# Attention over 64 key slots instead of 128, with the scores and the value products on small tiles of the array

## The chip, the cores and the metric

One core of one Trainium2 chip runs the whole program. The metric is the device time of one execution in microseconds. The kernel before takes 3732.73 us (median of 3 runs, 3732.47 to 3734.91).

## The reference, cut to what matters

The network is a small conditioning attention on 32 sequences of 128 tokens by 128 features, then six layers of a local attention and a gated feed-forward, and the input is added at the end. The change touches the local attention alone:

```python
for i in range(6):
    x = attn_layer(shift_tokens(x), Wqkv[i], q_scale[i], k_scale[i], Wo[i]) + x
    x = ffn_layer(shift_tokens(x), ln_g[i], ...) + x

def attn_layer(x, Wqkv, qs, ksc, Wo):          # 16 heads of 64
    q, k, v = split(x @ Wqkv)
    q, k = l2norm(q) * qs, l2norm(k) * ksc     # then rotary, with a scale and its inverse
    out = local_attention(q, k, v)             # windows of 32 queries
    return out @ Wo

def local_attention(q, k, v):                  # a window sees itself and the window before
    mask = (it < jb) | (it > jb + 32) | (jb == -1)
    sim = einsum('bhwie,bhwje->bhwij', bq, bk2) * 8.0
    attn = softmax(where(mask, -max, sim))
    return einsum('bhwij,bhwje->bhwie', attn, bv2)
```

So each window of 32 queries has at most 64 keys, and within them a query sees the 33 keys that end with its own.

## The kernel before, in words

The tokens of a sequence are the 128 partitions; a layer's attention goes through its 32 sequences one after another. Each engine has its own program, written out by hand as an ordered list of steps (`iteration`, one on each of PE L598, ACT L831, DVE L1121, POOL L1307). In one iteration an engine works on up to four sequences at four stages, `q[0]` to `q[3]`: a sequence is projected in `q[0]`, gets its transposes and scores in `q[1]`, its softmax and value products in `q[2]`, and its output product and norm in `q[3]`. Six iterations of a layer are written out at its start, three at its end, and a loop of two covers the rest. What lets a step begin is a semaphore wait in it; what comes next on an engine is fixed by its list.

The steps that the change and the prediction touch, with the buffers in PSUM (eight banks of 512 fp32 columns: two for projections, PJ; two for transposes of q and k, TR; two for scores, SC; one for transposed probabilities, PT; one for the attention output, OB):

- `project` (L508): six chunks of 512 columns, each three fp32r products, to PJ. ACT squares the q and k chunks (L790) and copies v (L802); DVE rotates the chunks from PJ (L1067) and sums the squares (L1075); POOL adds the rotated halves (L1290) and scales k with the inverse norms (L1296).
- `transpose_q`, `transpose_k` (L524, L532) and ACT's copies `copy_qT`, `copy_kT` (L778, L784): q and k with the head's 64 features on the partitions, two heads one above the other.
- `scores` (L540): half of the heads at a time. Each head is one product of 64 features by 128 queries by 128 keys, the even heads on the upper 64 rows of the array to one bank, the odd heads on the lower ones to the other: 8 products in a block, two blocks a sequence.
- `group_max` (L1087), for four groups of four heads: one custom instruction a head adds the mask to the scores, scales them with q's inverse norm, writes them to SBUF and takes the maximum.
- `exps` (L808): one exponential a head of 128 columns, with the sum of the row read out after each; `inverse_sum` (L1100) on DVE, `normalise` (L1302) on POOL, one pass of 512 columns a group.
- `transpose_prob` (L557), four products of 128x128 a group, and ACT's `copy_probT` (L815) for each of the four groups.
- `times_v` (L567): two blocks of 8 products, each head 128 keys by 64 features by 128 queries, on two column tiles of the array. DVE copies OB out after each block (`copy_oT`, L1104); `out_project` (L583) follows, then the residual and the norm.
- SP loads weights: `load_attn(l)` and `load_ffn(l)` (L348 to L352) wait for the layer before.

All line 365 instructions are made by the helper `mm`; the tiles tell them apart (`kT,qT` are the scores, `probT,v` the value products, `oT,wo` the output product). The conditioning stage at the start (to about 330 us) uses the same helper on packed tiles: `c_scores` (L406) and `c_shifted` (L428) on four row tiles, `c_times_v` (L442) on four column tiles.

Of the kernel before, what the change touches and what calls it, by code (L numbers as in the profile page):

```python
# [30 lines left out]
Seq = namedtuple("Seq", "it pos par place")  # L31
# [3 lines left out]
def build(nc, t):  # L35
# [11 lines left out]
    HG = 4  # L47
    assert D == 128 and N == 128 and H == 16 and DH == 64 and len(FCH) == 3

    with ExitStack() as ctx:  # L50
# [20 lines left out]
        maskf = sb("maskf", [128, 128])  # L71
# [17 lines left out]
        rnorm = sb("rnorm", [128, 32])  # L89
# [3 lines left out]
        v = sb("v", [128, 2, H, DH])  # L93
        held = sb("held", [1, 4])
        nmax = sb("nmax", [128, 4, HG])
        prob = sb("prob", [128, 4, HG, 128])
        probT = sb("probT", [128, 4, HG, 128])
        lsum = sb("lsum", [128, 4, HG])
        rl = sb("rl", [128, 4, HG])
# [40 lines left out]
        pT = probT  # L140
        spare4 = prob[:, :, :, :].rearrange("p a b c -> p (a b c)")
# [63 lines left out]
        max_done = [sem(f"max_done{g}") for g in range(4)]  # L205
        exp_done = [sem(f"exp_done{g}") for g in range(4)]
        rl_done = [sem(f"rl_done{g}") for g in range(4)]
        prob_done = [sem(f"prob_done{g}") for g in range(4)]
        probT_psum = [sem(f"probT_psum{g}") for g in range(4)]
        probT_done = [sem(f"probT_done{g}") for g in range(4)]  # L210
        av_done = [sem(f"av_done{i}") for i in range(2)]
# [74 lines left out]
        STAGES = 4  # L286

        def opening(base, n):
            return [Seq(base + (n - s), n - s, (n - s) % 2, n - s) if n >= s else None for s in range(STAGES)]

        def steady(a, n, side):
            return [Seq(a - s, None, (side - s) % 2, n - s) for s in range(STAGES)]

        def closing(base, n):
            return [Seq(base + (n - s), None, (n - s) % 2, n - s) if n - s < B else None for s in range(STAGES)]

# [15 lines left out]
        def _(sp):  # L312
            for dst, src in ((ident, "c_ident"), (maskf, "c_mask"), (hsel, "c_hsel")):
                sp.dma_start(dst[:, :], t[src]).then_inc(ld_const, 16)
# [12 lines left out]
            def load_attn(l):  # L327
                sp.dma_start(wqkv_raw.unsqueeze(1), t["Wqkv"][bass.ds(l, 1), :, :].rearrange("l p n -> p l n")).then_inc(ld_attn, 16)
                sp.dma_start(wo[:, :, :], t["Wo"][bass.ds(l, 1), :, :].rearrange("l (c p) n -> p (l c) n", p=128)).then_inc(ld_attn, 16)
                sp.dma_start(scl[:, 0:1, :], t["q_scale"][bass.ds(l, 1), :].unsqueeze(0).to_broadcast([128, 1, DH])).then_inc(ld_attn, 16)  # L330
                sp.dma_start(scl[:, 1:2, :], t["k_scale"][bass.ds(l, 1), :].unsqueeze(0).to_broadcast([128, 1, DH])).then_inc(ld_attn, 16)
# [16 lines left out]
            with sp.Fori(1, L) as l:  # L348
                sp.wait_ge(wo_done, l * B)
                load_attn(l)  # L350
                sp.wait_ge(ffn_done, l * NG * 2)
                load_ffn(l)  # L352
# [10 lines left out]
        def _(pe):  # L363
# [133 lines left out]
            pe.wait_ge(const_dve, 11)  # L497
# [42 lines left out]
            def scores(q, i):  # L540


                pe.wait_ge(qT_done[i], q.it + 1)
                pe.wait_ge(kT_done[i], q.it + 1)
                for side in range(2):
                    if i:
                        pe.wait_ge(max_done[side], q.it + 1)
                    elif later(q):
                        pe.wait_ge(max_done[2 + side], q.it)
                for k in range(HG):  # L550
                    for side in range(2):
                        r = slice(64 * side, 64 * side + 64)
                        last = mm(SC[side][:, k * 128:(k + 1) * 128], qT[r, 4 * i + k, :], kT[r, 4 * i + k, :])
                        if k == HG - 1:
                            last.then_inc(score_done, 1)

            def transpose_prob(q, g):  # L557
                pe.wait_ge(prob_done[g], q.it + 1)
                if g:
                    pe.wait_ge(probT_done[g - 1], q.it + 1)  # L560
                elif later(q):
                    pe.wait_ge(probT_done[3], q.it)
                for k in range(HG):
                    last = nc.tensor.transpose(PT[:, k * 128:(k + 1) * 128], prob[:, g, k, :], ident[:, :])  # L564
                last.then_inc(probT_psum[g], 1)

            def times_v(q, i):  # L567


                pe.wait_ge(probT_done[2 * i], q.it + 1)  # L570
                pe.wait_ge(probT_done[2 * i + 1], q.it + 1)
                pe.wait_ge(v_done[i], q.it + 1)
                if i:
                    pe.wait_ge(oT_done[0], q.it + 1)
                elif later(q):
                    pe.wait_ge(lv_done, q.it)
                for k in range(HG):
                    for side in range(2):
                        last = mm(OB[64 * side:64 * side + 64, k * 128:(k + 1) * 128], v[:, q.par, 8 * i + 2 * k + side, :],
                                  probT[:, 2 * i + side, k, :])  # L580
                last.then_inc(av_done[i], 1)
# [16 lines left out]
            def iteration(q, first_up=None):  # L598
                if q[3]:
                    times_v(q[3], 1)  # L600
# [3 lines left out]
                if q[1]:  # L604
                    project(q[1], 4)
                if q[2]:
                    transpose_prob(q[2], 0)
                if q[0]:
                    project(q[0], 0)
                if q[3]:  # L610
                    out_project(q[3])
                if q[0]:
                    project(q[0], 2)
                if q[1]:
                    transpose_q(q[1], 1)
                if q[3]:
                    norm_mean(q[3])
                if q[2]:
                    transpose_prob(q[2], 1)
                if q[1]:  # L620
                    transpose_k(q[1], 0)
                if q[0]:
                    project(q[0], 1)
                if q[3]:
                    norm_var(q[3])
                if q[1]:
                    scores(q[1], 0)
                if q[2]:
                    transpose_prob(q[2], 2)
                if q[0]:  # L630
                    project(q[0], 3)
                if q[1]:
                    transpose_k(q[1], 1)
                if q[2]:
                    times_v(q[2], 0)
                if q[0]:
                    transpose_q(q[0], 0)
                if q[2]:
                    transpose_prob(q[2], 3)
                if q[1]:  # L640
                    scores(q[1], 1)
                if q[0]:
                    project(q[0], 5)
# [811 lines left out]
```

## Time and profile before

| | |
|---|---|
| median of 3 runs | 3732.73 us |
| the profiled execution: time, span | 3736.04 us, 3733.8 us |
| busy: PE, DVE, ACT, POOL | 3538.1, 3225.2, 3120.4, 2498.5 us |
| granted TensorE clock, mean | 0.981 |
| HBM read, written | 23.19 MB, 2.10 MB |

PE is TensorE's matmuls and PEld its weight loads, which overlap them; DVE is VectorE, ACT ScalarE, POOL GpSimd, SP the engine that issues the DMAs. An fp32 product shows as two matmuls, each with its weight load; a transpose, an fp32r and a bf16 product show as one. In a row of a timeline the second number is the time from the first start to the last end, and since matmuls are pipelined, it reaches past the next group's start; the time that a group costs the queue is the distance of the starts. A mean duration of a matmul or a weight load likewise holds its way through the array.

### The profile page before, as it was taken

The numbers are of one execution on the slowest core, as the hardware profiler recorded it, in microseconds if no ns is written. First come the engines' busy times: TensorE is split into PE (matmuls) and PEld (weight loads), VectorE is DVE, ScalarE is ACT, GpSimd is POOL, SyncE is SP. The second block draws the span as 40 slices with busy tenths as digits, with TensorE's granted clock in tenths as the row PEclk, the third lists the DMA queues.
The fourth block names the chain that finished last, engine by engine and source line by source line (L and its number), as shares of the span: only waits on it lengthen the run. The fifth ranks groups of instructions, "written<-read, shape, count | busy, mean of one in ns | idle before, by whom it ended". The sixth has DMA issues, their size and how long they took to land.

```text
span 3733.8 us, 107155 instructions
## 1 busy us (share of the span) xinstructions
PE 3538.1 (95%) x32150; PEld 2903.0 (78%) x32150; DVE 3225.2 (86%) x11410; ACT 3120.4 (84%) x10429; POOL 2498.5 (67%) x2608
## 2 busy tenths in 40 slices
PE   7998999988999988999988999998999998999997
PEld 6776888866888876888876888876888875888885
DVE  5777999978999978999978999978999988999986
ACT  3446999976999976999986999985999985999993
POOL 1004888864888864888864888864888874888870
PEclk9999999999999999999999999999999998999998
DMA  1000000000000000000000000000000000000001
GB/s 54 15 14 1 1 0 0 0 24 7 1 0 0 0 24 7 1 0 0 0 24 7 1 0 0 0 12 19 1 0 0 0 0 30 2 0 0 0 0 46
DMA packets 29681, 27.29 MB, mean 7 GB/s; under 512 B 5454, under 2 KB 26956, under 8 KB 28748
## 3 DMA queue, kind: packets, MB, share of 16 engines
q1 hardware_dynamic: 29516, 25.30, 2.2%
q8 instruction: 78, 1.28, 0.1%
q14 instruction: 87, 0.71, 0.1%
HBM read 23.19 MB, written 2.10 MB: 7 GB/s over the span
## 4 chain that ended last, share of the span: by engine, by line
PE 80%; ACT 4%; DVE 4%; issue 3%; POOL 1%; DMA 0%; DVEq 0%; ACTq 0%; POOLq 0%; SPq 0%
PE bank L365 61%; PE bank L521 9%; PE bank L564 9%; ACT prob L811 2%; DVE resid L1190 1%; DVE hid_raw L1167 1%; ACT gate L878 1%; POOL region L1300 1%; DVE xr L1180 1%; DVE region L1073 0%; DVE xn L1185 0%; ACT region L794 0%; ACT hid L887 0%; ACT v L806 0%; DMA region<-in_x 0%
## 5 line engine op out<-in xcount | busy, mean ns | idle before, releaser
L811 ACT ACTIVATE prob<-prob,nmax 128x128 f32<-128x128 f32 x3072 | 1194.8, 396 | 2.9 <-DVE nmax L1096 2.9
L1294 POOL TENSOR_TENSOR region<-region 128x512 f32<-128x512 f32 x768 | 986.3, 1285 | 312.0 <-DVE region L1073 215.9
L365 PE MATMUL bank<-wqkv,xs 128*128 128x512 f32 x3456 | 1103.5, 429 | 35.7 <-issue 15.8
L1073 DVE TENSOR_TENSOR region<-bank,tab 128x1024 f32<-128x1024 f32 x768 | 917.2, 1213 | 28.0 <-ACT region L794 18.5
L1304 POOL TENSOR_TENSOR prob<-prob,rl 128x512 f32<-128x512 f32 x768 | 800.2, 1042 | 159.1 <-DVE rl L1102 157.7
L1096 DVE CUSTOM_DVE_ANT_0 prob<-bank,maskf,rnorm 128x128 f32<-128x128 f32 x3072 | 880.0, 347 | 14.1 <-issue 14.1
L365 PEld LDWEIGHTS bank<-wqkv,xs 128*128 128x128 f32 x3456 | 572.7, 192 | 177.8 <-issue 78.6
L1300 POOL TENSOR_TENSOR region<-region,rnorm 128x512 f32<-128x512 f32 x384 | 401.1, 1045 | 298.7 <-ACT rnorm L800 298.7
L811 ACT ACTIVATION_READ_ACCUMULATOR prob<-prob,nmax 128x1 f32 x3072 | 593.5, 193 | 0.0
L794 ACT ACTIVATE region<-bank 128x512 f32<-128x512 f32 x768 | 455.9, 594 | 80.3 <-PE bank L365 55.1
L1079 DVE TENSOR_REDUCE ss<-region 128x8 f32<-128x512 f32 x768 | 520.8, 679 | 0.0
L521 PE MATMUL bank<-ident,region 128*128 128x128 f32 x3072 | 472.9, 277 | 9.2 <-POOL region L1300 8.8
L564 PE MATMUL bank<-ident,prob 128*128 128x128 f32 x3072 | 470.2, 276 | 5.4 <-ACT probT L819 4.0
L365 PE MATMUL bank<-kT,qT 64*128 64x128 f32 x6144 | 446.2, 285 | 10.0 <-DVE nmax L1096 7.4
L819 ACT COPY probT<-bank 128x512 f32<-128x512 f32 x768 | 446.6, 582 | 8.6 <-PE bank L564 8.6
L521 PEld LDWEIGHTS bank<-ident,region 128*128 128x128 f32 x3072 | 362.5, 141 | 96.3 <-issue 31.8
L365 PEld LDWEIGHTS bank<-kT,qT 64*128 64x128 f32 x6144 | 373.4, 187 | 69.2 <-issue 48.2
L365 PE MATMUL bank<-probT,v 128*64 128x128 f32 x6144 | 420.2, 279 | 4.8 <-issue 4.3
L365 PEld LDWEIGHTS bank<-probT,v 128*64 128x64 f32 x6144 | 327.8, 136 | 104.4 <-issue 104.4
L564 PEld LDWEIGHTS bank<-ident,prob 128*128 128x128 f32 x3072 | 354.7, 141 | 60.5 <-issue 10.2
L365 PEld LDWEIGHTS bank<-oT,wo 128*128 128x128 f32 x3072 | 372.3, 192 | 18.8 <-issue 3.0
L365 PE MATMUL bank<-oT,wo 128*128 128x128 f32 x3072 | 374.8, 275 | 1.7 <-DVE oT L1108 1.7
(112 smaller groups left out, 4678.9 us busy)
## 6 DMA issues: line engine op xcount, KB each, us to landing
region<-in_Wqkv SPq DMA_DIRECT2D x6, 1536.0 KB, 6.4
wo<-in_Wo SPq DMA_DIRECT2D x6, 512.0 KB, 7.0
xin<-in_x SPq DMA_DIRECT2D x32, 64.0 KB, 1.8
xin<-in_fside SPq DMA_DIRECT2D x32, 64.0 KB, 1.9
out<-region SPq DMA_DIRECT2D x8, 256.0 KB, 2.3
w_raw<-in_W SPq DMA_DIRECT2D x6, 341.0 KB
w_raw<-in_W SPq DMA_DIRECT2D x6, 128.0 KB
w_raw<-in_W SPq DMA_DIRECT2D x6, 42.5 KB
```

Of the source, the lines that this page charges most:

```text
L365: return nc.tensor.matmul(out, lhsT, rhs, start=start, stop=stop, skip_group_check=not group)
L521: last = nc.tensor.transpose(to[:, k * 128:(k + 1) * 128], uv[:, c, 0, k * 128:(k + 1) * 128], ident[:, :])
L564: last = nc.tensor.transpose(PT[:, k * 128:(k + 1) * 128], prob[:, g, k, :], ident[:, :])
L794: nc.scalar.activation(sq[:, c, :], PJ[(2, 0, 3, 1).index(c) % 2][:, :], ACT.Square).then_inc(sq_done[c], 1)
L811: last = nc.scalar.activation(prob[:, g, k, :], prob[:, g, k, :], ACT.Exp, bias=nmax[:, g, k:k + 1], scale=-1.0, accum_out=lsum[:, g, k:k ...
L819: nc.scalar.copy(probT[:, g, :, :].rearrange("p a b -> p (a b)"), PT[:, :]).then_inc(probT_done[g], 1)
L1073: nc.vector.tensor_tensor(uv[:, c, :, :].rearrange("p a (h d) -> p a h d", h=8), x, tb, ALU.mult).then_inc(rot_done[c], 1)
L1079: nc.vector.tensor_reduce(ss[:, 8 * c:8 * c + 8], sq[:, c, :].rearrange("p (h d) -> p h d", h=8), AX.X, ALU.add).then_inc(ss_done[c], 1)
L1096: last = nc.vector.tensor_tensor_reduce(prob[:, g, k, :], SC[g % 2][:, k * 128:(k + 1) * 128], maskf[:, :], rnorm[:, h:h + 1], -3.0 * NEG, ...
L1294: nc.gpsimd.tensor_tensor(u, u, w[:, :, ::-1, :], ALU.add).then_inc(add_done[c], 1)
L1300: nc.gpsimd.tensor_tensor(u, u, rnorm[:, 16 + 8 * i:24 + 8 * i].unsqueeze(2).to_broadcast([128, 8, DH]), ALU.mult).then_inc(knorm_done[i], 1)
L1304: nc.gpsimd.tensor_tensor(prob[:, g, :, :], prob[:, g, :, :], rl[:, g, :].unsqueeze(2).to_broadcast([128, HG, 128]), ALU.mult).then_inc(pr ...
```

## The change

Only the keys that a window of queries can see are kept: 64 key slots a query instead of 128 keys. Queries 0 to 63 have the slots 0 to 63, queries 64 to 95 the keys 32 to 95, and queries 96 to 127 the keys 64 to 127.

- Scores: one block a sequence. A bf16 product of the identity with the mask puts the mask into both banks; then each head is four products of 64 features by 32 queries by 64 slots, on 64x32 tiles, that add to it. All eight even heads fill one bank, all odd heads the other.
- Softmax of the even heads: DVE takes the maximum of the whole bank, multiplies it with the inverse norms, and ACT makes eight exponentials of 64 columns straight from PSUM, with sums. Softmax of the odd heads: DVE takes the maximum, subtracts it into SBUF, POOL scales by the inverse norms, ACT makes one exponential of 512 columns, and DVE sums it.
- Two normalisations, two groups of four transposes (two heads in one 128x128 transpose) and two copies of the transposed probabilities, in place of four each.
- Value products: one block a sequence, on 64x64 tiles, to OB and PT side by side; three windows of queries a head. The window's 64 values must lie on the right half of the partitions, so SP copies shifted values `vw` from `v` with four DMAs a sequence. A bf16 product of 64 columns into OB stands ahead of the block. DVE's two copies of the output follow the block.
- The order lists of all engines are rewritten; PE's and ACT's begin their iteration with another sequence, so there are four closing iterations. `rnorm` has two buffers. `wo` is loaded with four DMAs in another order of heads. The conditioning stage's buffers that lay in `prob` and `probT` lie in `xb`.

The core of the diff:

```diff
+    SL = 64
+    WIN = ((0, 64, 0), (64, 32, 32), (96, 32, 64))
+    PARTS = ((0, 0), (32, 0), (64, 32), (96, 64))
...
+            def shift_values(l):
+                with sp.Fori(0, B // 2) as j:
+                    for side in range(2):
+                        it = sp.snap(l * B + j * 2 + side)
+                        sp.wait_ge(v_done[0], it + 1)
+                        sp.wait_ge(v_done[1], it + 1)
+                        sp.dma_start(vw[0:64, side, 1, :, :], v[64:128, side, 0, :, :]).then_inc(vw_done[side], 16)
...
+            with sp.Fori(0, L - 1) as l:
+                shift_values(l)
+                sp.wait_ge(wo_done, l * B + B)
+                load_attn(l + 1)
...
+            def scores(q):
+                for i in range(2):
+                    pe.wait_ge(qT_done[i], q.it + 1)
+                    pe.wait_ge(kT_done[i], q.it + 1)
+                    if later(q):
+                        pe.wait_ge((exp_done[0], sub_done)[i], q.it)
                 for side in range(2):
+                    mm(SC[side][:, :], ident_b[:, :], mask[:, :].unsqueeze(1).to_broadcast([128, 8, SL]), group=False)
+                for p in range(8):
+                    for a, b in PARTS:
+                        for side in range(2):
+                            r = slice(64 * side, 64 * side + 64)
+                            last = mm(SC[side][a:a + 32, p * SL:(p + 1) * SL], qT[r, p, a:a + 32], kT[r, p, b:b + SL], start=False, group=False)
+                last.then_inc(score_done, 1)
...
+            def times_v(q):
+                for i in range(2):
+                    pe.wait_ge(probT_done[i], q.it + 1)
+                    pe.wait_ge(v_done[i], q.it + 1)
+                pe.wait_ge(vw_done[q.par], q.half * 64 + 64)
+                if later(q):
                     pe.wait_ge(lv_done, q.it)
+                mm(OB[:, 0:SL], ident_b[:, :], mask[:, :])
+                for k in range(4):
+                    for w, (a, n, _) in enumerate(WIN):
+                        for t in range(2):
+                            for side in range(2):
+                                last = mm((OB, PT)[t][64 * side:64 * side + 64, k * 128 + a:k * 128 + a + n], values(q.par, t, 2 * k + side, w),
+                                          probT[64 * t:64 * t + 64, 4 * side + k, a:a + n])
+                last.then_inc(av_done, 1)
...
+            def exps(q, i):
+                if i:
+                    act.wait_ge(scaled_done, q.it + 1)
+                    last = nc.scalar.activation(prob[:, i, :, :], prob[:, i, :, :], ACT.Exp)
+                else:
+                    act.wait_ge(bias_done, q.it + 1)
...
+                    for p in range(8):
+                        last = nc.scalar.activation(prob[:, i, p, :], SC[i][:, p * SL:(p + 1) * SL], ACT.Exp, bias=nbias[:, p:p + 1],
+                                                    scale=rnorm[:, q.par, 2 * p + i:2 * p + i + 1], accum_out=lsum[:, i, p:p + 1])
...
+            def bank_max(q, i):
...
+                nc.vector.tensor_reduce(nmax[:, i, :], SC[i][:, :].rearrange("p (k n) -> p k n", k=8), AX.X, ALU.max,
+                                        negate=True).then_inc(max_done[i], 1)
+            def subtract_max(q, i):
...
+                nc.vector.tensor_tensor(prob[:, i, :, :], SC[i][:, :].rearrange("p (k n) -> p k n", k=8),
+                                        nmax[:, i, :].unsqueeze(2).to_broadcast([128, 8, SL]), ALU.add).then_inc(sub_done, 1)
```

The new order lists, in words, with A the sequence that is projected, B, C and D those one, two and three before it. PE: project B4, output product D, project A0, transpose q of B (second half), norm mean D, project A2, transpose probabilities C (first), transpose k of B (first), norm variance D, project A1, transpose k of B (second), project A3, transpose probabilities C (second), scores B, transpose q of A (first), value products C, project A5. DVE: squares B1, both output copies D, subtract maximum C, squares B2 and B3, reciprocal C, clamp B, residual D, sum of probabilities C, norm subtract D, reciprocal C, rotations and squares of A, maximum and bias of B's even heads, maximum of its odd heads. POOL: add B1, split of A's input with add B3 between, scale C, normalise C, scale k of B twice, normalise C, add A0, wait for the norm's square root of D, add A2, write the norm.

## Rows read from the trace of the kernel before

**Rows 1.** The page's parts 1 (busy time) and 4 (chain by engine).
```profile
PE 3538.1 (95%) x32150; PEld 2903.0 (78%) x32150; DVE 3225.2 (86%) x11410; ACT 3120.4 (84%) x10429; POOL 2498.5 (67%) x2608
...
PE 80%; ACT 4%; DVE 4%; issue 3%; POOL 1%; DMA 0%; DVEq 0%; ACTq 0%; POOLq 0%; SPq 0%
```
**Rows 2.** Busy time by engine (instructions), clock and DMA in one attention period.
```profile
700.88:715.90 15.02, 15.02 (x135) 12.63 (x134) 13.75 (x55) 14.44 (x52) 12.29 (x14) 1.00 0.00 0
```
**Rows 3.** PE's timeline in that period: start, duration, line, tiles, shapes, count.
```profile
700.88 1.16 PE L365 MATMUL bank<-kT,qT 64*128 64x128 f32 x16
701.98 0.65 PE L564 MATMUL bank<-ident,prob 128*128 128x128 f32 x4
...
703.69 1.09 PE L365 MATMUL bank<-probT,v 128*64 128x128 f32 x16
704.72 0.66 PE L521 MATMUL bank<-ident,region 128*128 128x128 f32 x4
...
710.69 1.95 PE L365 MATMUL bank<-oT,wo 128*128 128x128 f32 x16
712.39 0.93 PE L365 MATMUL bank<-wqkv,xs 128*128 128x512 f32 x3
713.16 0.60 PE L521 MATMUL bank<-ident,region 128*128 128x128 f32 x4
713.60 0.45 PE L365 MATMUL bank<-resid,mean_w 128*128 x2
713.89 0.60 PE L564 MATMUL bank<-ident,prob 128*128 128x128 f32 x4
714.32 0.60 PE L521 MATMUL bank<-ident,region 128*128 128x128 f32 x4
```
**Rows 4.** PE in the conditioning stage: packed blocks, one stretch's count, one group's mean.
```profile
172.33 1.08 PE L365 MATMUL bank<-probT,prob 128*32 128x128 f32 x32
173.23 1.06 PE L365 MATMUL bank<-probT,gate 128*32 128x128 f32 x32
...
172.32:172.35 0.03, 0.02 (x4) 1.00 0.00 0
...
178.53 0.40 PE L365 MATMUL bank<-mrow,ones_row 1*128 1x512 bf16 x4
178.75 1.04 PE L365 MATMUL bank<-xr,hid_raw 32*128 32x512 f32 x8
...
L365 PE MATMUL bank<-xr,hid_raw 32*128 32x512 f32 x256 | 34.1, 601 | 0.0
```
**Rows 5.** Weight loads of 128 and of 64 columns: groups, busy us, mean ns.
```profile
L365 PEld LDWEIGHTS bank<-kT,qT 64*128 64x128 f32 x6144 | 373.4, 187 | 69.2 <-issue 48.2
L365 PEld LDWEIGHTS bank<-probT,v 128*64 128x64 f32 x6144 | 327.8, 136 | 104.4 <-issue 104.4
```
**Rows 6.** ACT's timeline: from one group's first exponential to the next group's.
```profile
704.40 0.42 ACT L811 ACTIVATE prob<-prob,nmax 128x128 f32<-128x128 f32 x1
...
705.95 0.57 ACT L819 COPY probT<-bank 128x512 f32<-128x512 f32 x1
706.42 0.41 ACT L811 ACTIVATE prob<-prob,nmax 128x128 f32<-128x128 f32 x1
```
**Rows 7.** DVE's timeline: two groups of maxima, then sums, a copy and a rotation.
```profile
702.68 0.35 DVE L1096 CUSTOM_DVE_ANT_0 prob<-bank,maskf,rnorm 128x128 f32<-128x128 f32 x1
...
704.86 0.68 DVE L1079 TENSOR_REDUCE ss<-region 128x8 f32<-128x512 f32 x1
705.46 0.68 DVE L1108 COPY oT<-bank 128x512 f32<-128x512 f32 x1
706.05 1.22 DVE L1073 TENSOR_TENSOR region<-bank,tab 128x1024 f32<-128x1024 f32 x1
```
**Rows 8.** POOL's normalisations over the whole span: busy us, mean ns.
```profile
L1304 POOL TENSOR_TENSOR prob<-prob,rl 128x512 f32<-128x512 f32 x768 | 800.2, 1042 | 159.1 <-DVE rl L1102 157.7
```
**Rows 9.** A DMA of 512 KB: issues, KB each, us to landing.
```profile
wo<-in_Wo SPq DMA_DIRECT2D x6, 512.0 KB, 7.0
```

More of the change, by code:

```diff
@@ L29 @@
 EXP_LN = "natural_log_exp_and_others"
-Seq = namedtuple("Seq", "it pos par place")
+Seq = namedtuple("Seq", "it pos par place half")
 Cond = namedtuple("Cond", "n pos par half")
@@ L281, in heads, with opening, steady, closing @@
             return [8 * (g // 2) + 2 * k + g % 2 for k in range(HG)]
[L286 to L295, printed above, removed]
+        STAGES = 5
+        def opening(l, n):
+            return [Seq(l * B + (n - s), n - s, (n - s) % 2, n - s, l * (B // 2) + (n - s) // 2) if n >= s else None for s in range(STAGES)]
+        def steady(a, n, side, half):
+            return [Seq(a - s, None, (side - s) % 2, n - s, half + (side - s) // 2) for s in range(STAGES)]
+        def closing(l, n):
+            return [Seq(l * B + (n - s), None, (n - s) % 2, n - s, l * (B // 2) + (n - s) // 2) if n - s < B else None for s in range(STAGES)]
         TURNS = 3
@@ L669, in _ @@
                         n = pe.snap(j * 2 + side)
-                        iteration(steady(pe.snap(base + n), n, side))
-                for n in range(B, B + 3):
-                    iteration(closing(base, n), l if n == 34 else None)
+                        iteration(steady(pe.snap(base + n), n, side, pe.snap(l * (B // 2) + j)))
+                for n in range(B, B + 4):
+                    iteration(closing(l, n), l if n == 34 else None)
                 k0 = l * NG
@@ L900, in _ @@
                         n = act.snap(j * 2 + side)
-                        iteration(steady(act.snap(base + n), n, side))
-                for n in range(B, B + 3):
+                        iteration(steady(act.snap(base + n), n, side, act.snap(l * (B // 2) + j)))
+                for n in range(B, B + 4):
                     if n == 34:
@@ L1205, in _ @@
                         n = dve.snap(j * 2 + side)
-                        iteration(steady(dve.snap(base + n), n, side))
-                for n in range(B, B + 3):
+                        iteration(steady(dve.snap(base + n), n, side, dve.snap(l * (B // 2) + j)))
+                for n in range(B, B + 4):
                     if n == 33:
@@ L1310, in iteration @@
                 if q[1]:
-                    add(q[1], 2)
+                    add(q[1], 1)
                 if q[0]:
```

431 lines of the change are left out of this document (209 added, 222 removed).

## The prediction

> **What bounds the kernel now.** I read the page first: PE is busy for 95% of the span and carries 80% of the chain that ended last [rows 1]. The reader sees a TensorE-bound kernel, but a share of the whole span says nothing of which stage a change buys from, so I next took one steady stretch of the attention stage, from one first block of scores to the next one. It lasts 15.02 us, PE is busy for all of it at a granted clock of 1.00 (the 2.4 GHz level), and ACT is at 14.44, DVE at 13.75 and POOL at 12.29 [rows 2]. Attention runs 6 x 32 = 192 such periods, 2884 us in all. So a period is the sum of PE's instructions, ACT is only 0.6 us behind, and a saving on PE counts just as far as the other engines can follow.
>
> Then PE's instructions in order of time, where the start of one group to the start of the next is what the group costs the queue [rows 3]. Scores: 700.88 to 701.98, 1.10 us for half of the heads, so 2.20 a period. Attention times values: 703.69 to 704.72, 1.03, so 2.06. One transpose of four probability tiles: 713.89 to 714.32, 0.43, four times.
>
> **PE, part by part.** Untouched work: 15.02 - 2.20 - 2.06 - two of the four transposes (0.86) = 9.90 us. The two new blocks are what must be priced.
>
> Each fp32 matrix product is two instruction pairs (weights, matmul): 16 for 8 products in the old scores. The new scores are 8 x 4 x 2 = 64 products, 128 pairs of 64 columns; the new value product is 4 x 3 x 2 x 2 = 48 products, 96 pairs of 64 or 32 columns. Pair for pair that is 224 in place of 64, so all depends on how many run at once. No row has 64x32 or 64x64 tiles or fewer than 128 columns in a packed block. The nearest are the conditioning stage's packed blocks. Four column tiles: 32 pairs of 128 columns take 172.33 to 173.23, 0.90 us, eight rounds of four at 0.112 [rows 4]. Four row tiles with 512 columns: 1.04 us for two rounds, less 0.60 for one matmul from start to end, is 0.44 a round [rows 4]. Four times the columns, four times the round: a round costs its columns, about 0.86 ns each, whichever way the array is cut. That gives 0.055 for 64 columns. Two things may stop it. The starts: four matmuls start within 0.027 us [rows 4], so eight need 0.054, which just fits. The weights: loading 128 columns takes 187 ns and 64 takes 136 [rows 5], 0.8 ns a column, so 64 columns need 0.051 beside the matmul before. I take 0.057 for every round, the 32-column ones too (their weights still have 64 columns); the ends are 0.030 for those if weights don't bind, and 0.112 if nothing gets shorter.
>
> Scores: 16 rounds of eight x 0.057 = 0.91; two mask products of 512 bf16 columns, each at 0.22 (178.53 to 178.75, four row tiles side by side [rows 4]; one alone can't be shorter) = 0.43; entering and leaving the tile mode as today, 1.10 - 8 x 0.112 = 0.20. Together 1.55 against 2.20. Values: 24 rounds of four x 0.057 = 1.37, entering and leaving 1.03 - 8 x 0.112 = 0.14, the small mask product 0.05: 1.56 against 2.06. The period's PE work becomes 9.90 + 1.55 + 1.56 = 13.01 us.
>
> A rule speaks against this. The four starts within 0.027 us, about 7 ns each, are what I go by; yet over the whole 32 pairs the row gives 28 ns a pair. The Trainium skill, "TensorE: Matmul & The Clock Gate", Part 1, says that matmuls never start less than about 25 ns apart however few columns they have. By it the period would be an estimated 9.90 + 0.5 for the mask products + 224 x 0.025 = about 16.0 us instead of 13.0; the trace disagrees where four tiles start together, and no row here shows it for a longer burst of short matmuls.
>
> **The other engines.** ACT: sixteen exponentials go, four in 704.40 to 705.95 = 1.55, so 6.20 [rows 6]; two of four probability copies go, 705.95 to 706.42 = 0.47 each. Eight exponentials of 64 columns with their sums come, between half and all of 0.39; I take 0.34, 2.72, as the fixed part shows in the 0.39; and one of 512 columns, at a copy's 0.47. ACT: 14.44 - 6.20 - 0.94 + 2.72 + 0.47 = 10.5. DVE: four group maxima go, two of them 702.68 to 704.86 = 2.18, so 4.36 [rows 7] (two reciprocals go and a tiny product and its like come, which I set against each other); four passes over 512 columns come (two bank maxima, the subtraction, the sum of probabilities), each like 704.86 to 705.46 = 0.60: 13.75 - 4.36 + 2.40 = 11.8. POOL: four normalisations at 1042 ns [rows 8] become two and one scaling: 12.29 - 1.04 = 11.25. None reaches 13.
>
> **Waits.** Now both copies of the attention output follow one value block, since the block fills both banks together: two copies at 0.60 stand before the output product, where PE has two projections (0.77 each, 712.39 to 713.16 [rows 3]) to put in between. 1.20 plus two hand-overs of about 0.2 is near 1.54: I add 0.1. On SP the loop of value shifts now stands ahead of the next layer's weights: four DMAs of 128 KB a sequence behind both value copies. Today one DMA of 512 KB lands in 7.0 us [rows 9], and the shifted values, 512 KB too, are wanted a whole period later, so it costs nothing; without that cover a period would get up to those 7 us, and a quarter of it at least. SP's other work in the stage, the next layer's weights, waits for the stage's end in any case; three more DMAs there and two constants are nothing beside it.
>
> There is also a ring through PE and DVE. Scores, then maximum, tiny product, maximum, sum of squares and two copies on DVE (0.60 + 0.1 + 0.60 + 0.60 + 1.20 = 3.1), output product 1.70, projection 0.77, transpose 0.44, mean 0.29, a subtraction over 128 columns and a reciprocal 0.4 (less than one pass), one rotation 1.2, two projections 1.54, two transposes 0.9, scores 1.55: 11.9 us of work [rows 3, 7], with four changes of engine in it. At 0.1 to 0.3 us each that is 12.3 to 13.1, just under PE's sum. Two bounds this close don't hide in one another, so I put another 0.3 on. Period: 13.01 + 0.1 + 0.3 = 13.4 us, 1.62 less, x 192 = -311 us. At each layer's end the last sequence passes subtraction, scaling, sum and a second copy one after another, 0.6 + 1.04 + 0.6 + 0.6 = about 3 us at most: +18.
>
> **The sum.** The profiled execution took 3736.0 us; 3736 - 311 + 18 = 3443. The median of the runs is 3.3 less: 3440 us.
>
> **Rivals.**
> 1. *The instruction stream becomes the bound (slower).* If pairs can't follow one another faster than the 28 ns of the 32-pair row [rows 4], 224 pairs take 6.3 us, the period 9.90 + 6.3 + 0.5 for the masks = 16.7, and the kernel 3733 + 1.68 x 192 = 4055. The point that decides is (15.02 - 9.90 - 0.82) / 224 = 19 ns a pair; below it there is a gain. For it: no row holds a longer burst at less than 28. Against it: starts come in bunches of four with a gap after them, so it is the tiles, not the stream, that are late there. Chance 0.13, of which 0.05 is for a floor a little lower. By the skill's rule above, taken as that floor, it would be an estimated 3733 + 0.98 x 192 = about 3920.
> 2. *Rounds stay at 0.112 (the tiles don't get shorter with fewer columns).* Scores 0.43 + 16 x 0.112 + 0.20 = 2.42, values 0.05 + 24 x 0.112 + 0.14 = 2.88, period 15.2, with the layer ends about 3785. Against it: the 512-column round. Chance 0.06.
> 3. *The ring of waits takes over.* With hand-overs of 0.5 us, or PE's pairs at 12 ns, the period is 13.9 to 14.4: 3530 to 3640, still faster. For it: DVE's order has fewer things to do while it waits. Chance 0.16.
> 4. *The PE saving is there, but another engine's order eats it all* (POOL stands before the last adds until the norm's square root is there; its 11.25 us have the least freedom). Then no change, 3725 to 3745: chance 0.02.
>
> My forecast has 0.63. Its own range is 3350 (32-column rounds at 0.030 and no slip: period 13.0) to 3530. The stated range goes on through rival 3, to 3700, and leaves out rivals 1, 2 and 4, about 0.2. A measurement of this kernel tells about 0.2% from no change: faster 0.79, same 0.02, slower 0.19.
>
> **What would show it.** In the changed kernel's steady stretch: a period near 13.4 us with PE still busy nearly throughout; the score block about 1.5 us with 128 matmuls, the value block about 1.6 with 97; ACT near 10.5, DVE near 11.8, POOL near 11.2. PE idle ahead of the output product, put down to DVE's copy, would show the ring. I am wrong if the score block takes over 3 us with evenly spaced starts (rival 1), if blocks of eight start every 0.11 us (rival 2), or if PE shows over 1 us of waits a period (rival 3).

## The result, and the profile after

The changed kernel takes 3635.41 us (median; 3627.63 to 3639.69), the kernel before 3733.82 beside it (3732.47 to 3735.6; four runs each): a ratio of 0.9734, 95% interval 0.9717 to 0.9751. The forecast was 3440 us. The sign was right, and a third of the gain came. The time lies in the stated range, in the stretch of rival 3. The profiled execution took 3627.63 us, with a span of 3625.8.

The page's parts 1 and 4 of the kernel after, beside [rows 1]:

```profile
PE 3261.3 (90%) x61910; PEld 2644.8 (73%) x61910; DVE 3105.4 (86%) x5076; ACT 2541.0 (70%) x7165; POOL 2310.5 (64%) x2416
...
PE 59%; DVE 14%; issue 12%; ACT 2%; POOL 2%; DVEq 1%; DMA 0%; ACTq 0%; POOLq 0%; SPq 0%
```

PE's share of the chain fell from 80% to 59%. Two things took its place: DVE with 14%, and "issue" with 12%, time in which an engine waits for nothing that the profile shows. One steady period, from mask product to mask product (columns as in [rows 2]: PE, PEld, DVE, ACT, POOL, then the clock, the DMA share and GB/s), and PE's timeline in it, as in [rows 3]; the square bracket is the idle time ahead of a group and what ended it:

```profile
703.44:717.66 14.22, 13.44 (x291) 11.15 (x289) 13.22 (x22) 11.45 (x35) 11.35 (x12) 1.00 0.15 37
```
```profile
703.44 0.59 PE L396 MATMUL bank<-mask,ident_b 128*128 128x512 bf16 x2
703.96 1.48 PE L396 MATMUL bank<-kT,qT 64*32 64x64 f32 x128
705.38 0.66 PE L552 MATMUL bank<-ident,region 128*128 128x128 f32 x4
705.87 0.19 PE L396 MATMUL bank<-mask,ident_b 128*128 128x64 bf16 x1
...
707.52 1.67 PE L396 MATMUL bank<-wqkv,xs 128*128 128x512 f32 x6
709.97 2.02 PE L396 MATMUL bank<-oT,wo 128*128 128x128 f32 x16 [0.78 <-DVE oT L1167]
711.75 0.95 PE L396 MATMUL bank<-wqkv,xs 128*128 128x512 f32 x3
```

The period fell from 15.02 to 14.22 us: 13.44 us of PE's work and a wait of 0.78 for DVE's copies ahead of the output product. From start to start the scores with their mask cost 1.94 us (703.44 to 705.38), the values 1.65 (705.87 to 707.52). What DVE did before those copies, and what POOL did meanwhile:

```profile
705.48 0.69 DVE L1133 TENSOR_REDUCE nmax<-bank 128x8 f32<-128x512 f32 x1 [0.43 <-PE bank L396]
706.21 1.22 DVE L1143 TENSOR_TENSOR nbias<-nmax,rnorm 128x8 f32<-128x8 f32 x1
707.36 0.68 DVE L1133 TENSOR_REDUCE nmax<-bank 128x8 f32<-128x512 f32 x1
707.96 0.67 DVE L1121 TENSOR_REDUCE ss<-region 128x8 f32<-128x512 f32 x1
708.55 1.27 DVE L1167 COPY oT<-bank 128x512 f32<-128x512 f32 x2
```
```profile
706.12 1.28 POOL L1347 TENSOR_TENSOR region<-region 128x512 f32<-128x512 f32 x1
```

The tiny product `nbias = nmax * rnorm`, eight elements a partition, takes 1.22 us, as long as a rotation over 1024. It begins 0.09 us after POOL's sum and ends with it, at about 707.4. All of them over the run: minimum, median and maximum in ns, then the first and the last start:

```profile
L1143 DVE TENSOR_TENSOR nbias<-nmax,rnorm x192: 166/1222/1289, 332.3 to 3521.9; 128x8 f32<-128x8 f32 x192
```

So it can be done in 166 ns. Set against POOL's instructions one by one, the trace says when: 182 of the 192 begin while one of POOL's sums (`region<-region`) runs, take 0.77 to 1.29 us, and end 21 to 32 ns after that sum. The six that meet no POOL instruction take 166 to 168 ns. The Trainium skill, "SBUF — State Buffer", section "Who interferes with whom", says that a VectorE instruction with two SBUF inputs contends with a GpSimd instruction that reads SBUF, because its second input comes through a read interface that both engines share; that the lock on the shared ports is exclusive; and that a VectorE instruction with at most one SBUF input, outside the modes that use two ports, doesn't contend. The prediction didn't look at that rule; the rows above agree with it (1.22 us, up to the end of POOL's sum), and the first runs test it.

### The profile page after: what moved, and what is told of

Its sections match the earlier page's. It is cut to its first block, busy times and chain, and to the rows that moved or that the text cites. A ratio compares the mean times of both kernels' runs of the same rounds, so it can differ in the third digit from the quotient of the medians.

```text
span 3625.8 us, 157634 instructions
## 1 busy us (share of the span) xinstructions
PE 3261.3 (90%) x61910; PEld 2644.8 (73%) x61910; DVE 3105.4 (86%) x5076; ACT 2541.0 (70%) x7165; POOL 2310.5 (64%) x2416
## 3 DMA queue, kind: packets, MB, share of 16 engines
q8 instruction: 138, 2.26, 0.3%
## 4 chain that ended last, share of the span: by engine, by line
PE 59%; DVE 14%; issue 12%; ACT 2%; POOL 2%; DVEq 1%; DMA 0%; ACTq 0%; POOLq 0%; SPq 0%
PE bank L396 47%; PE bank L552 7%; DVE oT L1167 6%; PE bank L597 4%; DVE nmax L1133 4%; DVE hid_raw L1220 1%; DVE resid L1243 1%; POOL region L1347 1%; ACT gate L918 1%; ACT hid L927 1%; ACT prob L857 1%; DVE region L1115 0%; DVEq L1256 0%; POOL prob L1365 0%; DVE xr L1233 0%
## 5 line engine op out<-in xcount | busy, mean ns | idle before, releaser
L857 ACT ACTIVATE prob<-bank,nbias,rnorm 128x64 f32<-128x64 f32 x1536 | 597.7, 409 | 155.8 <-DVE nbias L1143 155.8
L396 PE MATMUL bank<-oT,wo 128*128 128x128 f32 x3072 | 392.5, 282 | 122.5 <-DVE oT L1167 122.5
L1365 POOL TENSOR_TENSOR prob<-prob,rl 128x512 f32<-128x512 f32 x384 | 403.7, 1051 | 59.4 <-DVE rl L1161 59.4
L817 ACT COPY qT<-bank 128x512 f32<-128x512 f32 x384 | 224.4, 584 | 241.6 <-PE bank L552 241.6
L1133 DVE TENSOR_REDUCE nmax<-bank 128x8 f32<-128x512 f32 x384 | 263.0, 685 | 117.7 <-PE bank L396 117.7
L396 PE MATMUL bank<-probT,vw 64*64 64x32 f32 (+1 forms) x12288 | 314.5, 218 | 27.6 <-issue 27.5
L396 PE MATMUL bank<-probT,v 64*64 64x64 f32 (+1 forms) x6144 | 315.8, 228 | 9.2 <-issue 9.2
L857 ACT ACTIVATION_READ_ACCUMULATOR prob<-bank,nbias,rnorm 128x1 f32 x1536 | 319.6, 208 | 0.0
L396 PEld LDWEIGHTS bank<-kT,qT 64*32 64x32 f32 x24576 | 254.0, 105 | 89.4 <-issue 89.4
L396 PEld LDWEIGHTS bank<-probT,vw 64*64 64x64 f32 x12288 | 289.1, 136 | 31.0 <-issue 31.0
L396 PE MATMUL bank<-kT,qT 64*32 64x64 f32 x24576 | 286.5, 225 | 6.5 <-issue 6.3
```

Source lines behind the costliest of these rows:

```text
L396: return nc.tensor.matmul(out, lhsT, rhs, start=start, stop=stop, skip_group_check=not group)
L817: nc.scalar.copy(qT[:, 4 * i:4 * i + 4, :].rearrange("p a b -> p (a b)"), TR[0][:, :]).then_inc(qT_done[i], 1)
L857: last = nc.scalar.activation(prob[:, i, p, :], SC[i][:, p * SL:(p + 1) * SL], ACT.Exp, bias=nbias[:, p:p + 1], scale=rnorm[:, q.par, 2 * ...
L1133: nc.vector.tensor_reduce(nmax[:, i, :], SC[i][:, :].rearrange("p (k n) -> p k n", k=8), AX.X, ALU.max, negate=True).then_inc(max_done[i], 1)
L1365: nc.gpsimd.tensor_tensor(h, h, rl[:, i, :].unsqueeze(2).to_broadcast([128, 8, SL]), ALU.mult).then_inc(prob_done[i], 1)
```

## Experiments

Times are medians of four runs unless said otherwise, with the ratio to the kernel before and its 95% interval. **First set: the tiny product.**

**One input from PSUM.** On the kernel after the change:

```diff
-nc.vector.tensor_tensor(nbias[:, :], nmax[:, i, :], rnorm[...], ALU.mult)
+nc.vector.scalar_tensor_tensor(out=nbias[:, :], in0=SC[i][...][:, 0, :], scalar=0.0,
+                               in1=rnorm[...], op0=ALU.mult, op1=ALU.add)
...
```

> The product of the negated maxima and the norms is replaced by an instruction of the same shape (128x8 out), on the same engine, in the same place and with the same waits, whose first input is one column per head of the score bank in PSUM, times 0.0, plus the norms; only the norms still come from SBUF. Left out: the maxima no longer enter the even heads' exponential. **Port theory**: the product was slow (median 1.222 us in the kernel after the change) because both its inputs lie in SBUF and GpSimd reads SBUF at that moment; with one input in PSUM it takes about 0.2 us, both oT copies are done before the output product's turn, its wait of 0.78 us falls below 0.1, the period goes from 14.22 to 13.4 to 13.6 us and the time to 3470 to 3520 us. **Rival** (the product waits for the result of the instruction ahead of it, or reads its strided norms slowly): it stays at 1.0 to 1.3 us, the period at 14.2 and the time at 3625 to 3645 us.

Measured: 3520.39 us (0.9421, 0.9406 to 0.9437).

```profile
L1143 DVE SCALAR_TENSOR_TENSOR nbias<-bank,rnorm x192: 165/166/169, 331.7 to 3414.0; 128x8 f32<-128x8 f32 x192
...
701.20:714.64 13.44, 13.44 (x291) 11.17 (x289) 12.28 (x22) 11.39 (x35) 11.32 (x12) 1.00 0.16 39
```

All 192 take 165 to 169 ns, the period is 13.44 us, and PE is busy for all of it. **Its control, the same instruction with the SBUF row** (`in0=nmax[:, i, :]`):

> The control of the run with the PSUM input: the same instruction (first input times 0.0 plus the norms), whose first input is now the row of maxima in SBUF, so that both inputs lie in SBUF again. Left out: the maxima don't enter the even heads' exponential. **Port theory**: median back at 1.0 to 1.3 us and the time at 3620 to 3645 us. **Rival** (the kind of instruction, and not the place of its input, made the difference): 0.17 us as with the PSUM input, and 3510 to 3525 us.

Measured, one run: 3631.21 us.

```profile
L1143 DVE SCALAR_TENSOR_TENSOR nbias<-nmax,rnorm x192: 166/1216/1225, 332.4 to 3525.3; 128x8 f32<-128x8 f32 x192
```

The place of one input is the whole difference: 1.05 us an instruction, some 111 us a run. The wait for the maxima and the strided read of the norms, which both kernels share, are out as causes. That the maxima have only just been written differs between the two; the run with eight scalars below reads them as freshly and isn't slow.

**The product on GpSimd.** `max_bias` leaves DVE's list and stands at the end of POOL's:

```diff
                 if q[3]:
                     norm_write(q[3])
+                if q[1]:
+                    max_bias(q[1], 0)
```

> The product is given to GpSimd, at the end of its list (behind the write of the normalised activations), and leaves VectorE's. All results are kept. **Port theory**: on GpSimd the product can't collide with GpSimd's own reads; it takes 0.1 to 0.4 us, VectorE is free 1.2 us earlier for the copies, the output product's wait falls below 0.1 us, the period goes to 13.4 to 13.6 us and the time to 3470 to 3530 us. **Rival** (GpSimd's list is a ring of its own, in which the product waits for the maxima and delays the sums behind it): GpSimd idles ahead of the product, the chunk-wise sums come later, and the time stays above 3580 us.

Measured: 3515.68 us (0.9414, 0.9398 to 0.943). Below, a line of the form "PE bank <- DVE oT" gives PE's waits for that tile: us in all, how many, and the longest.

```profile
L1351 POOL TENSOR_TENSOR nbias<-nmax,rnorm x192: 203/204/207, 331.6 to 3403.2; 128x8 f32<-128x8 f32 x192
...
699.26:712.70 13.44, 13.44 (x291) 11.16 (x289) 12.10 (x21) 11.40 (x35) 11.58 (x13) 1.00 0.16 39
...
PE bank L396 <- DVE oT L1159: 8.9, 6, 1.5
```

The same wait in the kernel after the change:

```profile
PE bank L396 <- DVE oT L1167: 122.5, 155, 1.5
```

PE's wait for the copies was 122.5 us in 155 periods; 8.9 us in 6 is left, one at each layer's end. Moving the product gives back 3635.41 - 3515.68 = 119.7 us.

**Eight scalar products in its place.**

```diff
+for p in range(8):
+    last = nc.vector.tensor_scalar(nbias[:, p:p + 1], nmax[:, i, p:p + 1], rnorm[:, q.par, 2*p+i:2*p+i+1], None, ALU.mult)
...
```

> On the kernel after the change, the product is written as eight of VectorE's products of a 128x1 column by a scalar per partition, in the same place; all results are kept. Each has one tensor in SBUF, and its scalar lies in SBUF too. **If a scalar doesn't count as a second input** they follow each other at 0.06 to 0.11 us (the pitch of the small reciprocals and clamps is 0.11), 0.5 to 0.9 us in all; the output product's wait falls to 0.1 to 0.5 us and the time to 3520 to 3590 us. **If it counts**, the first waits for GpSimd as the product did, the eight take 1.6 us or more, and the time rises to 3680 us or more.

Measured: 3609.61 us (0.9668, 0.9652 to 0.9684).

```profile
L1144 DVE TENSOR_SCALAR nbias<-nmax,rnorm x1536: 199/204/217, 332.2 to 3500.9; 128x1 f32<-128x1 f32 x192
...
701.91 1.06 DVE L1144 TENSOR_SCALAR nbias<-nmax,rnorm 128x1 f32<-128x1 f32 x8
702.88 0.68 DVE L1133 TENSOR_REDUCE nmax<-bank 128x8 f32<-128x512 f32 x1
```

A scalar doesn't count as a second input: none of 1536 waited (217 ns at most). But eight take 0.97 us from start to start, 0.12 each and just over the pitch that I allowed, so only 0.18 us of the 1.15 is won, and the time is 20 us above the expected stretch.

**The copies ahead of the second maxima.** The product stays slow; in DVE's list the two `copy_oT` come next, then `bank_max(., 1)` and `sum_squares(., 1)`.

> VectorE's list alone is reordered: the slow product stays where it is, and the two oT copies follow it at once, ahead of the second bank's maxima and of the sums of squares of chunk 1, which go behind them. **Ring theory** (the product costs time only because the copies for the output product are queued behind it): the product stays at about 1.2 us, yet the output product's wait falls from 0.78 to under 0.2 us and the time to 3490 to 3560 us; the upper part of that stretch is for the odd heads, whose subtraction, scaling and second transposes come 0.1 us later against a PE that is 0.78 us earlier. **Rival** (TensorE would wait for the next thing in the ring just as long, whatever comes first): the wait moves to the second transposes of the weights or to the scores, and the time stays above 3600 us.

Measured: 3672.15 us (0.983, 0.9813 to 0.9846): 37 us slower than the change itself, as the rival had it, though the wait moved to another place than the rival named.

```profile
705.60:719.85 14.25, 13.88 (x292) 11.23 (x289) 13.28 (x22) 11.29 (x35) 11.36 (x12) 1.00 0.15 37
```
```profile
711.34 2.02 PE L396 MATMUL bank<-oT,wo 128*128 128x128 f32 x16
713.45 0.93 PE L396 MATMUL bank<-wqkv,xs 128*128 128x512 f32 x3
714.22 0.60 PE L552 MATMUL bank<-ident,region 128*128 128x128 f32 x4
715.11 0.48 PE L396 MATMUL bank<-resid,mean_w 128*128 x2 [0.29 <-DVE resid L1172]
```

The wait ahead of the output product is gone, and the period is the same (14.25 us for 14.22). The output product now takes 2.11 us to its successor, where 1.78 is usual (the second copy is late), and the mean comes 0.89 after the transposes in place of 0.44, behind the residual sum, which stands on DVE behind the passes that were put off. So this new order only moved the wait. The 37 us are lost at the layers' ends: the six openings took 606.3 us in place of 590.3, and the six closings 368.5 in place of 340.6. Here and below an opening runs from a layer's first projection to its fifth output product, a closing from the 28th output product to the last.

**Second set: the score block**, which costs 1.42 us without its mask, with the product on DVE or on GpSimd. From here on the runs stand on the version with the product on GpSimd, where PE never waits in the steady stretch, unless another is named.

**Two halves of 64 products, with the transposes of q between them:**

```diff
 for p in range(8):
+    if p == 4 and between:
+        transpose_q(between, 0)
     for a, b in PARTS:
```

> On the version with the product on GpSimd (3515.68 us, period 13.44 us, TensorE never waiting): the 128 score products are cut in two halves of 64, and the four transposes of q that followed them stand between. **Supply theory** (the score block runs at about 7 ns a product as long as it has instructions in hand, then at the rate at which they come, 10 ns): the second half starts fast again; a half takes about 0.55 to 0.65 us, both 1.15 to 1.3 us where the block took 1.42; the period falls to 13.2 to 13.35 us and the time to 3475 to 3500 us. **Rival** (products on these tiles hinder each other, however they come): both halves together keep 1.4 us, the period stays at 13.4 to 13.5 and the time at 3510 to 3525 us.

Measured: 3604.21 us (0.9656, 0.964 to 0.9672), and both theories failed. The two halves, each up to the start of the next group:

```profile
701.16:701.94 0.78, 0.78 (x65) 0.69 (x64) 0.78 (x1) 0.75 (x3) 0.27 (x1) 1.00 0.00 0
702.53:703.52 0.99, 0.86 (x65) 0.72 (x65) 0.10 (x1) 0.04 (x1) 0.83 (x2) 1.00 0.00 0
```

0.78 + 0.99 = 1.77 us against 1.42. The cut adds two changes between small tiles and the whole array, which is the likely cause of the 0.35 us; no run separates it. The period grew by more, to 14.03 us in the next one, for which the transposes between the halves (0.59 us where they took 0.49) account in part.

**Half the columns moved:** `kT[r, p, b:b + 32]` into 32 columns of the bank.

> On the version with the product on GpSimd: each of the 128 score products moves 32 key columns in place of 64; its 32 weight columns, its tile and its number stay. Left out: the scores of the upper 32 key slots of each query, which keep the mask's value alone. **Load theory** (behind the first 32 products the block runs at 16.7 ns a product on each of the two halves of the rows, whatever is moved, because the weights of one half are brought in one after the other): the block keeps 1.3 to 1.42 us, the period 13.3 to 13.45, the time 3500 to 3520 us. **Column theory** (it runs at the pace of the columns moved through eight tiles): the block falls to 0.7 to 1.0 us, the period to 12.8 to 13.1, and the time below 3460 us.

Measured, one run: 3499.99 us, period 13.25. The score block's first 32 products and the whole of it (us, PE busy, products in brackets), for the version on GpSimd and then with half the columns:

```profile
699.78:700.04 0.26, 0.26 (x33) 0.26 (x33) 0.26 (x1) 0.23 (x2) 0.00 (x0) 1.00 0.00 0
...
699.78:701.20 1.42, 1.42 (x129) 1.32 (x129) 1.10 (x1) 0.89 (x3) 0.90 (x1) 1.00 0.00 0
```
```profile
710.46:710.63 0.17, 0.17 (x33) 0.17 (x33) 0.17 (x1) 0.14 (x2) 0.00 (x0) 1.00 0.00 0
...
sum 1.22, PE 1.22 PEld 1.18 DVE 1.09 ACT 0.88 POOL 0.71; mean PE 0.30 PEld 0.29 DVE 0.27 ACT 0.22 POOL 0.18
```

(A count takes in a product still under way from before.) The first 32 products start faster with half the columns: 0.17 us in place of 0.26. But a pause follows, and by the trace the 33rd starts 0.24 us after the first in place of 0.27. The other 96 take 1.05 us (1.22 - 0.17) in place of 1.16 (1.42 - 0.26), although half as much is moved. In the trace the starts of the 96 form two interleaved series, read here as the two halves of the rows, and each goes at 16.7 ns with 64 columns and with 32; what the two kernels share there is the number of pairs and their 32 weight columns. With 64 columns there are two stretches more in which only one series goes on. So the load theory's pace holds behind the first 32, and the faster start and the missing stretches are why the block (1.22 us) and the period came out just under that theory's stretch. Whether it is the weights' loading or the pairs' arrival that sets 16.7 ns these two runs don't tell apart.

**Third set: the layers' ends.** In the periods written out ahead of a layer's loop and behind it PE stops inside a block and waits for no semaphore that the profile shows. The kernel after, layer 1, opening:

```profile
908.55 0.46 PE L396 MATMUL bank<-kT,qT 64*32 64x64 f32 x31 [1.26 <-issue]
...
912.40 0.24 PE L396 MATMUL bank<-probT,vw 64*64 64x32 f32 x1 [1.27 <-issue]
```

No such gap stands inside the old kernel's score and value blocks. What ends these gaps can be read from the trace's DMA records: in the kernel after, each of the 38 gaps of over 0.5 us in such a block ends 1.2 to 1.6 us after a packet of the instruction queue has landed, although the run has only 138 packets. It is the same for all 41 gaps with the product on GpSimd, and for all in the three runs below. So in these gaps PE waits for its code. PE's waits put down to issue, and the instruction queue (packets, MB), before and after the change:

```profile
PE bank L365 <- issue: 22.1, 17, 3.3
q8 instruction: 78, 1.28, 0.1%
```
```profile
PE bank L396 <- issue: 63.5, 57, 3.3
q8 instruction: 138, 2.26, 0.3%
```

**Eight periods written out in place of six**, in PE's program alone (`range(8)`, the loop from `Fori(4, ...)`), on the kernel after:

> Only TensorE's program is changed: eight periods of each layer are written out ahead of its loop in place of six; the instructions, their order and their waits are the same. **Code theory** (TensorE stands still in written-out periods because the many short score and value products need more instructions than are brought in time): periods seven and eight of each layer show gaps of about 1 us that end in no wait, each takes 1 to 1.5 us longer than the period of the loop, and the run is longer by 6 layers x 2 x 1 to 1.3 us, so 3645 to 3655 us. **Rival** (the opening periods are slow because the pipeline is filling): periods seven and eight take the loop's 14.2 us, and the time stays within 3627 to 3640 us.

Measured: 3650.32 us (0.9776, 0.9758 to 0.9794).

```profile
PE bank L396 <- issue: 71.2, 63, 3.2
...
PE bank L552 <- issue: 6.3, 6, 1.1
...
q8 instruction: 163, 2.67, 0.3%
```

The time is as the code theory had it, 15 us more, with 25 packets more for 12 periods and issue waits up from 63.5 to 77.5 us. Its way there was only in part: the two periods took about 14.6 and 14.9 us for the loop's 14.2, some 6 us in all over six layers. The rest lies at the other end of the layers, where the six closings took 361.2 us for 340.6. The second layer's closing in this run, and the same in the kernel after; the last three columns are the granted clock, the DMA share and GB/s:

```profile
1290.57:1350.20 59.63, 50.90 (x988) 0.91 0.12 28
```
```profile
1285.27:1341.61 56.34, 48.22 (x988) 0.97 0.12 30
```

**Four written out**, on the version on GpSimd (`range(4)`, `Fori(2, ...)`):

> On the version with the product on GpSimd, TensorE's program alone is changed: four periods of each layer are written out ahead of its loop in place of six, and the loop runs from period four; instructions, order and waits are the same. **Code theory**: two written-out periods with their gaps go, so that the run with eight of them is turned round (it cost 15 us): 3495 to 3507 us. **Rival** (the pipeline's filling makes the opening slow, or the loop's first pass then has the gaps of the periods removed): 3511 to 3520 us.

Measured: 3519.0 us (0.9431, 0.9414 to 0.9448): no gain, though packets fell to 108 and issue waits from 67.9 us to 57.2 (51.5 and 5.7, at two lines). All six openings together took 569.4 us in place of 580.2, and the six closings 362.7 in place of 345.1. One closing of this run, stretch by stretch (us, PE busy, granted clock, DMA share, GB/s):

```profile
1282.00:1284.00 2.00, 1.38 (x103) 1.00 0.03 8
1284.00:1286.00 2.00, 0.44 (x27) 1.00 0.00 0
1286.00:1288.00 2.00, 1.91 (x97) 0.85 0.03 8
1288.00:1290.00 2.00, 0.45 (x2) 0.50 0.00 0
...
1302.00:1304.00 2.00, 2.00 (x6) 0.50 0.00 0
1304.00:1306.00 2.00, 2.00 (x9) 0.89 0.03 8
```

Inside the score block PE stands still for 2.09 us, to 1285.5; from between 1286 and 1288 the granted clock is 0.50, the 1.2 GHz level, where it was 1.00, and it stays there until 1304, some 17 us. All six closings have one such gap, of 1.54 to 2.09 us. In five the clock fell within 4 us of its end, and they took 60.5 to 61.2 us. In the fifth layer it didn't (a gap of 1.85 us, a mean clock of 0.97), and that closing took 58.3. So such a gap can cost twice, itself and the work behind it at half the clock; that the gap alone brings the clock down isn't shown. Why the gap fell there with this length of code and not with the other stays open.

**One written-out period less at either end**: PE's loop runs over periods 5 to 32.

```diff
-for n in range(6): iteration(opening(l, n))
-with pe.Fori(3, B // 2) as j:
-    for side in range(2):
-        n = pe.snap(j * 2 + side)
+for n in range(5): iteration(opening(l, n))
+with pe.Fori(2, B // 2) as j:
+    for side in (1, 0):
+        n = pe.snap(j * 2 + 2 - side)
...
-for n in range(B, B + 4):
+for n in range(B + 1, B + 4):
```

> On the version with the product on GpSimd, TensorE's program alone: its loop runs over periods 5 to 32 of a layer in place of 6 to 31, so that one written-out period goes from the opening and one from the closing; instructions, order and waits are the same. **Code theory**: about 25 code packets less (138 to about 113) and one gap of about 1 us less at either end of a layer, 3500 to 3510 us. **Rival** (the run with four periods written out: the gaps go, and the same time is lost elsewhere): 3512 to 3522 us.

Measured: **3492.33 us (0.9354, 0.9338 to 0.9369)**, the fastest here, 143 us below the change and 8 us better than expected.

```profile
PE bank L396 <- issue: 47.6, 43, 3.1
...
q8 instruction: 108, 1.77, 0.2%
```

The six closings, in the version on GpSimd and then in this run (us, PE busy, PE's mean):

```profile
sum 345.06, PE 301.19; mean PE 50.20
```
```profile
sum 330.15, PE 291.90; mean PE 48.65
```

Issue waits fell by 20 us and the time by 23. Most of that lies in the closings, 15 us: the two gaps that each of them had (11 us in all) are gone, and the clock is at 0.91 to 1.00 where it was 0.86 to 0.97. The six openings took 578.7 us in place of 580.2, although the gaps in their blocks shrank from 34 to 23 us; what took the place of those stays open. The Trainium skill, "Runtime: NRT & Kernel Launch", section "Instruction fetch mechanics", has code come in blocks of 16 KiB and calls the cost of going from one to the next mostly hidden. The size fits (2.26 MB in 138 packets is 16.4 KB); "hidden" doesn't in a block of short products, where these gaps are about 1 us (47.6 us in 43 here).

## Why the prediction was wrong

**Right:** the bound. PE's sum sets the period wherever no ring exceeds it: 13.44 us with the product moved, 13.4 forecast. Kept work 9.85 us (13.44 - 1.94 - 1.65) for 9.90. Values 1.65 for 1.56: less 0.12 for the mask product and the 0.14 of the ends, 24 rounds of 0.058 on average, 64 columns and 32 taken together. ACT 11.45 for 10.5 and DVE 13.22 for 11.8 were low, the latter by the slow product above all; POOL 11.35 for 11.25. The shifted values cost nothing that a wait shows. Rivals 1 and 2 are out: 128 pairs take 1.42 us, 11 ns each, so these blocks show no floor of 25 ns, and the rounds did shrink.

**The step that failed: "a tiny product and its like come, which I set against each other".** I priced the product by its size, at 0.1 us, and put that into the ring. It took 1.22 us, because both its inputs lie in SBUF while POOL reads there. By the rows of the steady period the ring is 1.94 us of scores, 4.59 from their end to the output product (DVE's steps with a change of engine at either end, 705.38 to 709.97), and 7.69 of PE's own list from there to the next scores (709.97 to 717.66): 14.22 in all, the period. With the product at 0.17 it would be an estimated 13.2, below PE's sum of 13.44, and with the product quick or moved the period was indeed 13.44. This one term is 119.7 of the 195 us that were missed. I did name the wait that would show it (the output product behind DVE's copies), but priced rival 3 by hand-overs of 0.5 us, and not by an instruction on the ring. The hand-overs took 0.10 us (705.38 to 705.48) and 0.15 (709.82 to 709.97). So it was the right place with the wrong cause, and that the time lies in rival 3's stretch is luck.

**The score term was mis-sized:** 1.94 us for 1.55. The mask products cost 0.52 for 0.43; the 128 products 1.42 for 1.11, since rounds of eight near 0.057 hold for the first 32 alone (0.26 us for four rounds). With the values' 0.09 more and the kept work's 0.05 less this is 0.43 us a period, 83 us a run. It hid in the sum, because the 0.4 us that I had added for copies and ring proved to be unneeded once the product was off the ring: 13.44 beside 13.4 is two errors that cancel.

**The layers' ends:** +18 us forecast, for the dependent steps of the last sequence. From 3733.8, 192 periods at 1.58 us less (15.02 - 13.44) would give 3430.4; the version on GpSimd takes 3515.7, so the ends cost 85. I had no term for code. With 224 pairs in place of 64 in every written-out period, and a fourth closing period, there were 60 packets more, and PE's issue waits rose by 45.8 us (22.1 to 67.9); the rest I didn't split between the lower clock and the longer chain of the last sequence. So of the 195 us, to within 1: product 120, ends 67 (85 - 18), period 8 (0.04 x 192).

## What to carry to other kernels

Price a small instruction on a ring by where its operands lie and by what the neighbouring engine does at that moment, not by its elements: on VectorE beside a busy GpSimd, keep one input in PSUM or give the instruction to GpSimd. When matmuls are cut small, count the pairs as code too: keep such blocks inside loops and time it (two written-out periods fewer at the opening gave nothing here, one fewer at either end gave 23 us), and look for gaps without a wait, and for a fallen clock behind them, wherever periods are written out. The one order list that was rearranged around the slow instruction only moved the wait.

## What the runs showed of the hardware

- A VectorE instruction of 8 elements a partition took 166 ns with one input in PSUM and a median of 1216 ns with both in SBUF beside GpSimd, ending 21 to 32 ns after GpSimd's instruction; a scalar per partition from SBUF doesn't count (204 ns, 217 at most).
- Small products on eight tiles start 8 ns apart for 32 products (0.26 us), then take 12 ns each over the rest of the block and its end (1.16 us for 96), and the second figure depends little on the columns moved (1.05 us with half).
- In written-out code, each gap of over 0.5 us inside a block of short products (38 in the kernel after) ended 1.2 to 1.6 us after a packet of 16.4 KB on the instruction queue had landed. One such gap, of 2.09 us, was followed by a clock of 0.50 for some 17 us; another, of 1.85 us in the same place, was not.
